# GpSimd's share of the first stage done by VectorE, and scores made two visits ahead

**Profiler page.** One profiled execution on the slowest core, in us unless ns is written; L12 is line 12 of the kernel. 1 busy time (PEld: TensorE's weight loads), 2 busy tenths in 40 slices (PEclk: granted clock), 3 DMA queues, 4 the chain that ended last, 5 costly groups with the idle time before them and its releaser, 6 DMA issues.

```text
span 660.0 us, 8354 instructions; the slowest of 8 cores (652.5 to 660.0 us)
## 1 busy us (share of the span) xinstructions
PE 628.8 (95%) x3236; PEld 519.8 (79%) x3236; DVE 421.0 (64%) x634; ACT 257.9 (39%) x428; POOL 263.0 (40%) x173
## 2 busy tenths in 40 slices
PE   7879999998999999999999999999989899999996
PEld 4658678786788877888788887888867888888885
DVE  4778989888864767367783677836689651232335
ACT  5344543343622542435424354243534241333211
POOL 2845644334500432354623546235442643444200
PEclk8888998999989999999999999999998889899999
DMA  8523433230250112102131021311112433330001
GB/s 232 194 102 122 120 134 96 96 95 33 64 192 1 64 65 65 37 29 63 35 96 34 31 60 37 96 32 33 58 41 65 129 95 97 95 96 32 1 1 64
DMA packets 22135, 50.02 MB, mean 76 GB/s; under 512 B 1744, under 2 KB 10064, under 8 KB 21456
## 3 DMA queue, kind: packets, MB, share of 16 engines
q1 hardware_dynamic: 13264, 41.10, 20.3%
q10 hardware_dynamic: 8832, 8.39, 4.0%
HBM read 44.24 MB, written 5.24 MB: 75 GB/s over the span
## 4 chain that ended last, share of the span: by engine, by line
PE 68%; DVE 19%; issue 5%; ACT 5%; DMA 3%; SPq 0%; DVEq 0%
PE bank L56 11%; PE bank L58 10%; PE bank L57 10%; DVE proj L748 6%; PE bank L1237 3%; PE bk_ov L1274 2%; PE bk_ok L1392 2%; PE bk_ab L56 2%; PE bank L1242 2%; PE bk_ab L57 2%; PE bk_ab L58 2%; DVE part_lo L781 2%; ACT part_hi L565 1%; DMA proj<-w2t 1%; PE bk_u L58 1%
## 5 line engine op out<-in xcount | busy, mean ns | idle before, releaser
L477 POOL TENSOR_TENSOR pack_lo<-stage,pack_hi 128x1024 fp32r<-128x1024 f32 (+1 forms) x67 | 163.2, 2452 | 207.5 <-ACT pack_hi L528 207.4
L528 ACT ACTIVATE pack_hi<-stage 128x1024 fp32r<-128x1024 f32 x68 | 68.7, 1044 | 11.0 <-PE bk_ov L58 8.3
L748 DVE TENSOR_TENSOR proj<-proj 128x1024 f32<-128x1024 f32 x32 | 63.2, 1977 | 3.7 <-DMA proj<-w2t 3.7
L56 PE MATMUL bank<-pack_hi,x_hi 128*128 128x512 f32 x124 | 52.5, 424 | 0.0
L58 PE MATMUL bank<-pack_hi,x_lo 128*128 128x512 f32 x124 | 48.9, 394 | 0.0
L56 PE MATMUL bank<-x_hi,pack_hi 128*128 128x512 f32 x120 | 48.8, 407 | 0.0
L57 PE MATMUL bank<-pack_lo,x_hi 128*128 128x512 f32 x124 | 48.6, 392 | 0.0
L57 PE MATMUL bank<-x_lo,pack_hi 128*128 128x512 f32 x120 | 48.4, 403 | 0.0
L58 PE MATMUL bank<-x_hi,pack_lo 128*128 128x512 f32 x120 | 48.3, 403 | 0.0
L56 PE MATMUL bank<-ws_hi,pack_hi 128*128 128x512 f32 x88 | 35.1, 399 | 0.5 <-POOL pack_lo L477 0.5
L58 PE MATMUL bank<-ws_hi,pack_lo 128*128 128x512 f32 x88 | 34.8, 396 | 0.0
(11 more groups left out here) (308 smaller groups left out, 1710.2 us busy)
## 6 DMA issues: line engine op xcount, KB each, us to landing
stage<-w SPq DMA_DIRECT2D x16, 512.0 KB, 4.2
stage<-wkv SPq DMA_DIRECT2D x12, 512.0 KB, 3.8
stage<-x_pre SPq DMA_DIRECT2D x11, 512.0 KB, 3.6
proj<-w2t ACTq DMA_DIRECT2D x4, 1024.0 KB, 6.0
w2f<-rows ACTq DMA_DIRECT2D x4, 1024.0 KB, 5.7
stage<-wg SPq DMA_DIRECT2D x8, 512.0 KB, 3.4
stage<-wo SPq DMA_DIRECT2D x8, 512.0 KB, 4.0
stage<-w2f SPq DMA_DIRECT2D x8, 512.0 KB, 4.1
```

Of the source, the lines that this page charges most:

```text
L56: pe.matmul(out, a_hi, b_hi, start=(start and n == 0), stop=False)
L477: pool.tensor_tensor(lo[:, at], stage_of(name)[0][:, at], hi[:, at], ALU.subtract).then_inc(pack_ready, 1)
L528: act.activation(parts(name)[0][:, span(name)], raw[:, span(name)], ACT.Copy).then_inc(pack_hi_ready, 1)
L748: dve.tensor_tensor(dst[:, :, e], src[:, :, 0], src[:, :, 1], ALU.subtract if e else ALU.add)\
```

**Old kernel.**

| what | value |
|---|---|
| time, median of 3 runs | 656.36 us (656.23 to 666.15) |
| the profiled execution: its own time, span of the slowest core | 661.84 us, 660.0 us |
| busy share: PE, DVE, ACT, POOL | 95%, 64%, 39%, 40% |
| first stage, 15 to 170 us: PE waits at the sums for part_lo (VectorE) | 10.1 us in 9 waits |
| first stage, 48 to 88 us: busy us of PE, DVE, ACT, POOL | 38.18, 34.71, 19.50, 23.63 |
| butterflies (L748): min, median, max of 32 | 1,207, 1,213, 3,421 ns |
| first clip, last clip (L768) start at | 12.48 us, 166.97 us |

**Computes.**

```python
s = clip(x @ Ws, -32, 32)              # per head; 64 slots
z = cumlogsumexp(s, axis=time); p = exp(s - z); g = exp(z_before - z)
hk = hk * g + k (outer) p;  ok = q . hk;  pv = softmax(ok)
hv = hv * g + p (outer) v;  o = pv . hv
o  = o * rsqrt(mean(o*o) + 1e-5) * g_norm_weight * silu(x @ Wg)
x  = layernorm(x + o @ Wo)
h  = fwht(silu(x @ W1.T) * (x @ W3.T))
x  = layernorm(x + h @ W2.T)
```

**Modification.** GpSimd's loop over the visits goes; it keeps the two zeroings at the start and the packs after the last visit. VectorE splits the other packs of the stage and adds to e_sum, between its own operations. TensorE's order goes from one visit ahead to two from visit 3 on, and the two first S units of the next stage take the places of the scores that are past the end.

```diff
--- before.py
+++ after.py
@@ -195,6 +195,7 @@
 PACKS = list_packs()
 PACK_AT = {name: k for k, name in enumerate(PACKS)}
 WARM_UP = 4
+TWO_AHEAD = 3
 BY_DVE = 1
 FIRST_PARTS = 1 + KT
 assert len(PACKS) == len(PACK_AT) == 2 + NPRE + 2 + 8 * NG + len(FFN_PACKS)
@@ -478,16 +479,8 @@
 
             pool.memset(e_sum, 0.0).then_inc(sum_zeroed, 1)
             pool.memset(minus_half[:, :], -0.5).then_inc(half_set, 1)
-            pool.wait_ge(sum_zeroed, 1)
-            split_low(*AT_START[BY_DVE:])
-            for i in range(VISITS):
-                s, hf, c = visit(i)
-                pool.wait_ge(pre_exp_ready, i + 1)
-                if i:
-                    pool.wait_ge(pre_summed, i)
-                at = e_sum[:, HALF * hf:HALF * (hf + 1)]
-                pool.tensor_tensor(at, at, e_raw[i % 2], ALU.add).then_inc(pre_summed, 1)
-                split_low(*AFTER_VISIT.get(i, []))
+
+            pool.wait_ge(pack_ready, PACK_AT[AFTER_VISITS[0]] - BY_DVE)
             split_low(*AFTER_VISITS)
             pool.wait_ge(half_set, 1)
 
@@ -759,6 +752,14 @@
                     at = g_sum[:, k, HALF * hf:HALF * (hf + 1)]
                     dve.tensor_tensor(at, at, four[k], ALU.add).then_inc(g_added, 1)
 
+            def prefix_low(*names):
+
+                for name in names:
+                    hi, lo = parts(name)
+                    dve.wait_ge(pack_hi_ready, PACK_AT[name] + 1)
+                    at = span(name)
+                    dve.tensor_tensor(lo[:, at], stage_of(name)[0][:, at], hi[:, at], ALU.subtract).then_inc(pack_ready, 1)
+
             for i in range(VISITS):
                 s, hf, c = visit(i)
                 dve.wait_ge(pre_s_done, i + 1)
@@ -773,14 +774,22 @@
                         hi, lo = parts(name)
                         dve.wait_ge(pack_hi_ready, k + 1)
                         dve.tensor_tensor(lo, stage_of(name)[0][:, :], hi, ALU.subtract).then_inc(first_ready, 1)
+                    prefix_low(*AT_START[BY_DVE:])
                     dve.wait_ge(cst_in, 48)
                 levels = levels_of(i)
                 for level, e in levels[:1]:
                     butterfly(sl, level, e)
                 dve.wait_ge(pre_hi_ready, i + 1)
                 dve.tensor_tensor(e_lo[i % 2], e_raw[i % 2], e_hi[i % 2], ALU.subtract).then_inc(pre_lo_ready, 1)
+                if i:
+                    dve.wait_ge(pre_summed, i)
+                else:
+                    dve.wait_ge(sum_zeroed, 1)
+                at = e_sum[:, HALF * hf:HALF * (hf + 1)]
+                dve.tensor_tensor(at, at, e_raw[i % 2], ALU.add).then_inc(pre_summed, 1)
                 if i % SUPER == 0 and i // SUPER >= 3:
                     add_sums(i // SUPER - 1)
+                prefix_low(*AFTER_VISIT.get(i, []))
                 for level, e in levels[1:]:
                     butterfly(sl, level, e)
                 for sl in had_slice(i, LEVELS) + had_slice(i, LEVELS + 1):
@@ -1297,12 +1306,19 @@
 
             warm_up()
             first_scores()
+            def scores(i):
+
+                if i < VISITS:
+                    pre_scores(i)
+                else:
+
+                    transposed("S", 0, i - VISITS)
+
             for i in range(VISITS):
-                if i + 1 < VISITS:
-                    pre_scores(i + 1)
-                else:
-
-                    transposed("S", 0, 0)
+                if i <= TWO_AHEAD:
+                    scores(i + 1)
+                if i >= TWO_AHEAD:
+                    scores(i + 2)
                 for sl in had_slice(i, LEVELS + 1):
                     hadamard(sl, 0)
                     hadamard(sl, 1)
@@ -1310,7 +1326,6 @@
                 for sl in had_slice(i, LEVELS + 1):
                     hadamard(sl, 2)
                     hadamard(sl, 3)
-            transposed("S", 0, 1)
             pe.wait_ge(pre_summed, VISITS)
 
             pe.wait_ge(had_scaled, 4 * W2_SLICES)
```

**After the run.** New time over old: 0.9766, so faster.

| what | before | after |
|---|---|---|
| time, median | 656.30 us (4 runs) | 640.94 us (4 runs) |
| ratio, with 95% interval | | 0.9766 [0.9753, 0.9779] |
| spans of the cores in the profiled execution (661.84 us before, 641.18 us after) | 652.5 to 660.0 us | 634.6 to 639.3 us |
| core 6: last clip starts at; first reduction for z_pre, in the next stage, at | 167.1, 180.3 us | 151.9, 166.7 us |
| core 6: from that reduction to the end of the span | 473.2 us | 472.6 us |

The gain lies in the first stage: on core 6 what follows the first reduction for z_pre starts 13.6 us earlier and takes as long as before (472.6 against 473.2 us).

What follows compares the result with a forecast made beforehand. VectorE's in-order loop was taken to bound the first stage. Gains of 13 to 17 us from the third clip and 1 to 2 us from the first visits, minus 2 to 4 us at the end, led to 643 us, range 637 to 650.

Steps and rivals of the forecast that it cites:

- the step that missed: First stage, TensorE: scores two visits ahead make waits for part_lo nearly vanish, so both engines run near 5.9 us a visit.
- The main cause: First stage: GpSimd's interference slows VectorE's loop; silencing it returns 2.2 us on the butterfly, 0.7 us on the low part.
- The price of a visit: First stage, VectorE: a visit with butterflies and a split takes about 5.6 us instead of 6.7.
- The seven terms: VectorE's visit with butterflies and a split, written as 0.6 + 1.1 + 0.3 + 0.6 + 0.6 + 1.1 + 1.1 = 5.6 us.
- its floor: TensorE, first stage: sums 2.86 us, scores about as much, so at least 5.6 us; 5.8 to 5.9 with Hadamard products.
- the 13 to 17 us forecast: First stage, from the third clip: some 21 visits each lose 0.6 to 0.8 us of their time.
- the first visits, held by a load: Start of the first stage: these visits give a gain of 1 to 2 us.
- the end of the stage: First stage's end: second S unit no longer hides the last scaling, ScalarE's copies hold VectorE; loss of 2 to 4 us.

**Why the prediction was right, and the step that missed.**

**The main cause.** In the first stage VectorE's loop over the visits set the pace, and much of that loop was standing still behind GpSimd: a butterfly of 1.21 us took 3.40 us under a GpSimd split, a low part of 0.69 us took 1.37 us under GpSimd's sum. With GpSimd silent VectorE took on 39.0 us of splits and sums and got 51.9 us of its own time back. The moved work alone, with scores still one visit ahead, gives the whole gain (640.9 us, 0.9761 of before; the full change 640.94 us). GpSimd operations that nobody needs, put beside the changed kernel, took it to 690.61 us.

**The price of a visit: right, by a sum that does not add up.** Forecast was 5.6 us for a visit with butterflies and a split, and about 5.9 us on average with TensorE's Hadamard products. The seven terms as the prediction writes them add up to 5.4 us; between the starts of the operations the trace has 0.60 + 1.14 + 0.40 + 0.61 + 0.60 + 1.14 + 1.14 = 5.63 us, so the total was right and the terms were rounded down. Likewise twice the 2.86 us set down for TensorE's twelve matmuls is 5.7 us and not the 5.6 us given as its floor; in the changed kernel the twelve of the sums took 2.73 us. From the third clip to the last the kernel before took 139.9 us (mean of the eight cores; 6.66 us a visit), the changed one 125.3 us (5.97 us a visit). That is 14.6 us of the 13 to 17 us forecast.

**The other terms.** For the first visits, held by a load, 1 to 2 us were forecast: the third clip starts at 26.0 instead of 27.1 us (means of the eight cores), but the cores scatter by 2 us either way, so this term is not shown. For the end of the stage a loss of 2 to 4 us was set down, for the unit of the next stage that no longer hides the last scaling and for copies of ScalarE. From the last clip to the first reduction for z_pre 14.8 us now pass instead of 13.2, a loss of 1.6 us, which was put too dear; 1.1 us of it is the order of the scores, as with one visit ahead that stretch takes 13.7 us. Taken together the first reduction comes 14.2 us earlier (mean of the eight cores), and the time fell by 15.4 us; where the last microsecond comes from stays open. The forecast of 643 us was 2 us too high, most of it by the end of the stage.

**What does the waiting.** In the kernel before, the butterfly that began at 69.21 us under GpSimd's split of 68.91 to 71.53 us ended at 72.61 us, 1.08 us later, about its whole own length: the two do not share, one waits for the other's end. VectorE's clips, which read their input from PSUM and not from SBUF, did not wait: on core 6 of the kernel before, the clips of 16.74 and 26.37 us ran wholly under a GpSimd operation and took 0.68 us as always. The Trainium skill, page "SBUF — State Buffer", section "SBUF: two separate sides", calls the port pair that VectorE and GpSimd share "an **exclusive lock**, not a bandwidth split", held for the whole instruction, for VectorE operations with two SBUF inputs against a GpSimd operation that reads SBUF. The traces agree in both directions: with the splits alone back on GpSimd a split that began together with a butterfly took 3.49 us instead of 2.4 to 2.6.

**The step that missed: the scores two visits ahead.** The prediction said that a whole further block of matmuls over the chain of clip, exponential, high part and low part makes TensorE's waits for the low part nearly vanish, so that both engines run near 5.9 us. The waits for the low part did fall, from 13.2 to 1.0 us (core 6), but the pace does not come from there: with scores put back to one visit ahead the time stayed at 640.9 us, the loop at 125.2 us and TensorE's waits at 4.3 us (3.7 us with two visits ahead, of which 2.7 us are for the clips; 14.4 us before). The waits went because VectorE reached its clips sooner. Even one visit ahead, the sums of the visit before and the next scores, about 2.8 us each, stand between a visit's scores and its sums, and from clip to the end of the low part VectorE needs 2.8 us (100.78 to 103.61 us). The block ahead already covers that chain; what was late was its start, since VectorE was still in the visit before: a clip of the kernel before started 3.2 us after its scores were done, when a butterfly ended that had waited behind GpSimd.

**The parts of the change.** Mean span of the cores with a clock of 0.98 or more, each kernel's executions together:

| kernel | mean span |
|---|---|
| before | 652.9 us |
| scores two visits ahead alone | 650.5 us |
| and the sum on VectorE | 647.4 us |
| and the splits on VectorE: the full change | 637.4 us |
| the full change with scores one visit ahead | 637.0 us |
| the full change with the sum back on GpSimd | 638.1 us |

In this order the scores bring 2.4 us, the sum 3.1 us and the splits 10.0 us. Once VectorE does the splits, the other two are worth next to nothing: the last three kernels of the table all take 125.2 to 125.4 us from the third clip to the last. In these three, from 75 to 152 us of core 6, the chain of work that ended last runs over TensorE, so a faster VectorE has little left to win in that stretch. Splitting 128x1024 elements keeps GpSimd busy for 2.4 to 2.6 us and stops VectorE for about 2.2 us of it, where VectorE does the split itself in 1.22 us. By what path the scores and the sum gain while the splits are still on GpSimd was not tried further.

**What to carry to other kernels.**

In this kernel an operation given to GpSimd was not free for VectorE, even where nobody waited for its result. Look for VectorE operations of one shape with two durations in the trace, and see what GpSimd was doing at the longer ones: the waiting is inside the duration and not in the idle time before it. If VectorE paces the stage and does the operation in less time than it stands still for it, try the operation on VectorE. Before the order of issue is deepened, see whether the chain is late because it is long or because its first engine comes late; here it was the second, and working further ahead brought a small part of what the moved work did.

**What the runs showed that was not expected.**

The order of TensorE's work two visits ahead was worth 2.4 us on the mean core while GpSimd was in the stage, too little to show in the time of the slowest core (0.9978), and nothing without it (0.9761 with one visit ahead against 0.9766).

TensorE's granted clock over the first stage of the kernel before (12 to 170 us; a mean, 1 being the full 2.4 GHz) was 0.94 on core 3, where TensorE was busy 146.3 us of it, and 0.99 on core 6, where it was busy 142.5 us. The first reduction for z_pre came at 180.2 us on the one and 180.3 us on the other: while VectorE set the pace, a clock lower by this much did not show in the stage's time.
